# The experts' weights of each token, broadcast to partitions by DMA through DRAM

## The edit

The table and its matmuls are gone. Once the weights of a sequence stand in `cT`, SyncE stores them to DRAM (16 KB) and reads them back with a partition stride of zero, so that each partition of a tile gets its expert's row of 512 weights; a tile with the border of two experts takes two such DMAs. The rows land in a ring of 8 tiles in SBUF, and VectorE multiplies by them from there. The experts fill exactly 11 tiles (8 x 176 = 11 x 128) and the shared expert the last three. The order of tiles is turned (`at_tile`), so that tiles 0 to 2 of a sequence are the shared expert's, and these aren't scaled. In the prologue the unpacking of the weights of tile 1 and the projection of tile 0 stand ahead of the router's product, and the ranking and the transposing of its result stand behind tile 0's product. The ones for the shared expert are no longer set, and the `lt` tile is filled from the table by DMA in place of a memset.

```diff
@@ -339,15 +339,12 @@
             add("c_recip")
             if moe:
                 add("router")
+                add("weights", 1)
+                add("project", 0)
                 opening("routerT")
+                add("project", 1)
                 opening("logits")
-                add("project", 0)
-                add("weights", 1)
                 opening("share")
-                add("project", 1)
-                add("table")
-                opening("rank")
-                opening("combine")
             else:
                 add("weights", 1)
         for t in tiles:
@@ -360,10 +357,12 @@
             if first and t + 2 < nt:
                 add("weights", t + 2)
             beside(t, 2)
-            if moe:
-                add("spread", t, ring=True)
             beside(t, 3)
             add("product", t)
+            if moe and tiles[0] == 0 and t == 0:
+                opening("rank")
+                opening("combine")
+                opening("even")
             beside(t, 4)
             if moe and tiles[-1] == nt - 1 and t in (8, 9):
                 add("next_center" if t == 8 else "next_norm")
@@ -409,6 +408,9 @@
     NT = -(-hidden // P)
     TW = 2 * D + D
     NSTAGE = 3
+    ROUTED = NE * DE // P
+    ROWS = 8
+    SHARED = NT - ROUTED
     prologue, opening, body, final, BEFORE, EXTRA, NMISC = feed_forward_steps(NT, moe is not None)
     LAST = NSEQ - 1
     with ExitStack() as ctx:
...
@@ -482,16 +483,18 @@
             eqm = m.sb("eqm", [P, TT, NE, NE])
             cnt = m.sb("cnt", [P, TT, NE])
             cmb = m.sb("cmb", [P, TT, 16])
-            cT = m.sb("cT", [P, 2, SEQ], F32R)
+            cT = m.sb("cT", [P, 2, SEQ])
+            c_dram = nc.dram_tensor(f"{tag}_weights_of_experts", [NSEQ, NE, SEQ], F32, kind="Internal").ap()
             r_loaded = m.sem("r_loaded")
-            spread_loaded = m.sem("spread_loaded")
             rh_done = m.sem("rh_done")
             rl_done = m.sem("rl_done")
             set_up = m.sem("set_up")
             exp_done = m.sem("exp_done")
             rt_link = m.sem("rt_link")
             cmb_ready = m.sem("cmb_ready")
-            cT_ready = m.sem("cT_ready")
+            hg_done = m.sem("hg_done")
+            cT_stored = m.sem("cT_stored")
+            row_landed = [m.sem(f"row_landed{j}") for j in range(0, ROUTED, 3)]
         SHARE_LINKS, RANK_LINKS = 4, 4
         RT_LINKS = SHARE_LINKS + RANK_LINKS
         block = ctx.enter_context(nc.Block())
@@ -506,6 +509,20 @@
 
         def weights_of(n, rows):
             return of(cT, n)[rows].rearrange("p a n -> p (a n)")
+
+        def owners(j):
+
+            cuts = [j * P] + [e * DE for e in range(NE) if j * P < e * DE < (j + 1) * P] + [(j + 1) * P]
+            return [(lo - j * P, hi - j * P, lo // DE) for lo, hi in zip(cuts, cuts[1:])]
+
+        def pieces(j):
+            return sum(len(owners(i)) for i in range(j - j % 3, min(j - j % 3 + 3, ROUTED)))
+
+        def routed(t):
+            return moe and t % NT >= SHARED
+
+        def routed_count(b, t):
+            return b * ROUTED + (t // NT * ROUTED + t % NT - SHARED)
 
         def everything(engine, section):
 
@@ -518,11 +535,7 @@
         @block.gpsimd
         def _(pool):
             if moe:
-                nc.gpsimd.memset(cT[:].bitcast(F32), 0.0).then_inc(set_up, 1)
-                nc.gpsimd.memset(lt[:], 0.0).then_inc(set_up, 1)
                 nc.gpsimd.memset(cmb[:], 0.0).then_inc(set_up, 1)
-                pool.wait_ge(set_up, 3)
-                nc.gpsimd.memset(cmb[:, :, NE:NE + 1], 1.0).then_inc(set_up, 1)
 
             def section(steps, b, item, n):
                 for kind, _, _ in steps:
@@ -548,11 +561,8 @@
                         act.wait_ge(w_loaded[t % NSTAGE], (t // NSTAGE + 1) * 16)
                         nc.scalar.activation(wh[:, t, :], stage[:, t % NSTAGE, :], ACT.Copy).then_inc(wh_done, 1)
                     if kind == "router":
-                        act.wait_ge(r_loaded, 32)
+                        act.wait_ge(r_loaded, 48)
                         nc.scalar.activation(router[0][:], router_raw[:], ACT.Copy).then_inc(rh_done, 1)
-                    if kind == "table":
-                        act.wait_ge(spread_loaded, 16)
-                        nc.scalar.activation(spread[:], spread_raw[:], ACT.Copy).then_inc(rh_done, 1)
                     if kind == "xT":
                         act.wait_ge(misc_ready, item + i + 1)
                         nc.scalar.activation(tile_of(xTh, n, args[0]), misc[i % 2][:], ACT.Copy).then_inc(xh_ready, 1)
@@ -567,8 +577,8 @@
                         nc.scalar.activation(sg[:, t % 2, :], gb[t % 2][:], ACT.Silu).then_inc(s_done, 1)
                     if kind == "high":
                         t, = args
-                        if moe:
-                            act.wait_ge(misc_free, item + last_item(steps, s, "spread", t) + 3)
+                        if routed(t):
+                            act.wait_ge(hg_done, routed_count(b, t) + 1)
                         else:
                             act.wait_ge(hf_done, b * NT + t + 3)
                         act.wait_ge(dn_done, b * NT + t + 1)
...
@@ -659,11 +669,9 @@
                         assert link_count == RT_LINKS
                     if kind == "combine":
                         bank = misc[i % 2]
-                        nc.vector.tensor_copy(weights_of(n, slice(0, 16)), bank[0:16, :]).then_inc(cT_ready, 1)
-                        dve.wait_ge(cT_ready, n + 1)
-                        nc.vector.tensor_tensor(weights_of(n, slice(32, 48)), bank[0:16, :],
-                                                weights_of(n, slice(0, 16)).bitcast(F32),
-                                                ALU.subtract).then_inc(misc_free, 1)
+                        if not isinstance(n, int) or n >= 2:
+                            dve.wait_ge(cT_stored, n * 16 - 16)
+                        nc.vector.tensor_copy(weights_of(n, slice(0, NE)), bank[0:NE, :]).then_inc(misc_free, 1)
                     if kind == "even":
                         nc.vector.memset(pause[:], 0.0).then_inc(misc_free, 1)
                     if kind == "low":
@@ -677,14 +685,15 @@
                         dve.wait_ge(u_ready, b * NT + t + 1)
                         if not isinstance(b, int) or t >= 2:
                             dve.wait_ge(hl_done, b * NT + t - 1)
-                        nc.vector.tensor_tensor(hf[:, t % 2, :], sg[:, t % 2, :], ub[t % 2][:],
+                        product = hf if routed(t) else hg
+                        nc.vector.tensor_tensor(product[:, t % 2, :], sg[:, t % 2, :], ub[t % 2][:],
                                                 ALU.mult).then_inc(hf_done, 1)
-                        if moe:
-                            c = last_item(steps, s, "spread", t)
-                            dve.wait_ge(misc_ready, item + c + 1)
+                        if routed(t):
+                            j = t % NT - SHARED
+                            dve.wait_ge(row_landed[j // 3], (b + t // NT + 1) * (16 * pieces(j)))
                             dve.wait_ge(hf_done, b * NT + t + 3)
-                            nc.vector.tensor_tensor(hg[:, t % 2, :], hf[:, t % 2, :], misc[c % 2][:],
-                                                    ALU.mult).then_inc(misc_free, 1)
+                            nc.vector.tensor_tensor(hg[:, t % 2, :], hf[:, t % 2, :], rows[:, j % ROWS, :],
+                                                    ALU.mult).then_inc(hg_done, 1)
                     if kind == "c_recip":
                         dve.wait_ge(c_loaded, 16)
                         nc.vector.reciprocal(tail["dcol"][:], tail["dcol"][:]).then_inc(c_recips, 1)
...
@@ -821,13 +828,6 @@
                         project(gb[t % 2], 0, t, whose).then_inc(g_ready, 1)
                         pe.wait_ge(hf_done, b * NT + t + 1)
                         project(ub[t % 2], KD, t, whose).then_inc(u_ready, 1)
-                    if kind == "spread":
-                        t, = args
-                        whose = n if t % NT < AHEAD else b
-                        if t % NT == 0:
-                            pe.wait_ge(misc_free, item + last_item(steps, s, "combine") + 3)
-                        nc.tensor.matmul(bank[:], spread[:, t % NT * P:(t % NT + 1) * P], weights_of(whose, slice(0, P)),
-                                         start=True, stop=True).then_inc(misc_ready, 1)
                     if kind == "down":
                         t, = args
                         first, last = t % NT == 0, t % NT == NT - 1
@@ -853,12 +853,37 @@
 
         @block.sync
         def _(sp):
+            def store_weights(n):
+
+                first = 0 if n == 0 else n * NMISC + BEFORE + EXTRA * (n > 1) - NMISC
+                steps = prologue if n == 0 else opening if n == 1 else body
+                sp.wait_ge(misc_free, first + last_item(steps, len(steps), "combine") + 3)
```

(39 more changed lines are left out.)

## What the kernel has to compute

```python
def _L0_ffn_ref(x, W_router, We_gate, We_up, We_down, Ws_gate, Ws_up, Ws_down):
    shared = jax.nn.silu(x @ Ws_gate) * (x @ Ws_up) @ Ws_down
    scores = jax.nn.softmax(x @ W_router, axis=-1)
    topk_vals, topk_idx = jax.lax.top_k(scores, TOP_K)
    onehot = jax.nn.one_hot(topk_idx, E, dtype=x.dtype)
    combine = jnp.einsum('bsk,bske->bse', topk_vals, onehot).reshape(b * s, E)
    xf = x.reshape(b * s, d)
    h = jax.nn.silu(jnp.einsum('td,edh->eth', xf, We_gate)) * jnp.einsum('td,edh->eth', xf, We_up)
    y_all = jnp.einsum('eth,ehd->etd', h, We_down)
    routed = jnp.einsum('etd,te->td', y_all, combine)
    return routed.reshape(b, s, d) + shared
...
x = x + _layernorm(_L0_attn_ref(_layernorm(x), ...))
x = x + _layernorm(_L0_ffn_ref(_layernorm(x), ...))
x = x + _layernorm(_L1_attn_ref(_layernorm(x), ...))
x = x + _layernorm(_L1_ffn_ref(_layernorm(x), ...))
```

## Baseline

| What | Value |
|---|---|
| median of three runs | 2036.28 us |
| the profiled execution, its own time | 2040.33 us |
| its span in the profile | 2038.5 us |
| TensorE busy, over the span | 1851.9 us (91%) |
| VectorE busy | 1318.4 us (65%) |
| ScalarE busy | 1112.7 us (55%) |
| GpSimd busy | 906.6 us (44%) |
| mean granted TensorE clock | 0.964 |
| spreading matmuls (L829) | 56, the first at 1001.6 us, the last at 1262.8 us |
| VectorE's scaling by their results (L686) | 56, 687 ns each |
| DMA | 67.41 MB, mean 33 GB/s |

### Profiler output for the unedited kernel

How to read it: one execution, slowest core, us unless ns; L and a number is a source line. 1 busy time by engine, 2 the same in 40 slices (tenths; PEclk the granted TensorE clock), 3 DMA queues, 4 the chain that set the end, 5 groups by cost and what they waited for, 6 DMA issues and landing times. The chain is left out here.

```text
span 2038.5 us, 28338 instructions
## 1 busy us (share of the span) xinstructions
PE 1851.9 (91%) x8031; PEld 1337.1 (66%) x8031; DVE 1318.4 (65%) x3087; ACT 1112.7 (55%) x2102; POOL 906.6 (44%) x757
## 2 busy tenths in 40 slices
PE   5889889999898999898799999899999999997997
PEld 3666666666666666665577877777667667664776
DVE  5666766767667667764476765567657666644665
ACT  2686667777677667766433232256456465564221
POOL 3476646767577656765100000155446345442000
PEclk8899999999999999998899999799999999998999
DMA  2001101110111001111410012000000000003000
GB/s 99 22 28 38 33 24 51 39 42 29 50 38 44 28 27 53 33 33 33 122 38 1 1 41 87 1 2 18 11 18 23 7 17 21 17 12 88 12 22 21
DMA packets 37755, 67.41 MB, mean 33 GB/s; under 512 B 13808, under 2 KB 16496, under 8 KB 37104
## 3 DMA queue, kind: packets, MB, share of 16 engines
q1 hardware_dynamic: 37616, 65.77, 10.3%
HBM read 62.46 MB, written 2.88 MB: 32 GB/s over the span
## 5 line engine op out<-in xcount | busy, mean ns | idle before, releaser
L1429 POOL TENSOR_TENSOR a_probs_l<-a_probs,a_probs_h 128x512 fp32r<-128x512 f32 x320 | 427.5, 1342 | 279.2 <-ACT a_probs L1500 162.2
L1429 POOL TENSOR_TENSOR lent_high<-a_probs,lent_high 128x512 fp32r<-128x512 f32 x160 | 207.3, 1296 | 255.2 <-ACT a_probs L1500 154.3
L1500 ACT ACTIVATE a_probs<-a_score 128x512 f32<-128x512 f32 x480 | 286.1, 596 | 26.0 <-POOL lent_high L1429 22.6
L1498 ACT ACTIVATE a_probs_h<-a_score 128x512 fp32r<-128x512 f32 x320 | 191.9, 600 | 198.3 <-PE a_score L1877 194.2
L567 ACT ACTIVATE f_sg<-f_gate 128x512 f32<-128x512 f32 x88 | 52.7, 598 | 272.0 <-PE f_gate L755 271.9
L1498 ACT ACTIVATE lent_high<-a_score 128x512 fp32r<-128x512 f32 x160 | 96.0, 600 | 152.0 <-PE a_score L1877 150.8
L1671 DVE CUSTOM_DVE_ANT_0 a_misc<-a_misc,layer_mask_row 128x384 f32<-128x384 f32 (+1 forms) x256 | 154.6, 645 | 28.2 <-PE a_misc L1846 24.4
L1877 PE MATMUL a_score<-a_qa,a_keyh 128*128 128x512 f32 x320 | 138.3, 432 | 32.4 <-ACT a_probs L1500 27.5
L1846 PE MATMUL a_misc<-a_keyh,a_qa 128*128 128x512 f32 (+3 forms) x512 | 158.8, 391 | 8.1 <-DVE a_mcol L1671 8.1
L1509 ACT ACTIVATE a_drow<-a_pv 1x512 f32<-1x512 f32 x192 | 113.2, 589 | 96.6 <-PE a_pv L1890 92.8
L1890 PE MATMUL a_pv<-a_probs_h,a_Vh 128*128 128x512 f32 x320 | 149.0, 466 | 5.0 <-POOL a_probs_l L1429 4.1
(11 more groups left out here) (258 smaller groups left out, 4741.8 us busy)
## 6 DMA issues: line engine op xcount, KB each, us to landing
a_rtile<-a_recips SPq DMA_DIRECT2D x120, 128.0 KB, 2.9
f_stage<-in_f_weights SPq DMA_DIRECT2D x22, 384.0 KB, 3.5
a_wq_raw<-in_a_query SPq DMA_DIRECT2D x16, 512.0 KB, 3.7
t_wo<-in_a_out SPq DMA_DIRECT2D x16, 512.0 KB, 3.6
t_wo<-a_recips SPq DMA_DIRECT2D x56, 128.0 KB, 2.9
a_rowsums<-a_drow SPq DMA_DIRECT2D x192, 2.0 KB
t_out<-a_recips SPq DMA_DIRECT2D x4, 512.0 KB, 6.2
t_out<-in_a_wo SPq DMA_DIRECT2D x1, 2048.0 KB, 8.0
```

What stands on the lines that cost most here:

```text
L1429: nc.gpsimd.tensor_tensor(probs_l[:, i % 2, :], probs[:, i % WHOLE, :], probs_h[:, i % 3, :].bitcast(F32), ALU.subtract).then_inc(lows_rea ...
L1498: nc.scalar.activation(probs_h[:, i % 3, :], score[i % 2][:], ACT.Exp, scale=scale)
L1500: nc.scalar.activation(probs[:, i % WHOLE, :], score[i % 2][:], ACT.Exp, scale=scale).then_inc(probs_ready, 1)
```

## Forecast, written ahead of the run

The prediction took TensorE, busy 50.00 of 50.00 us in the first feed forward, as the bound. Its terms, -12.9 for the matmuls, +1.5 for the start and +1 for the weight queue, summed to -10.4, so 2026 us, range 2018 to 2036.

## Timing with the edit

New time over old: 0.9941, so faster.

Nine runs of the changed kernel have a median of 2020.21 us (2009.19 to 2029.51); nine of the kernel before (the first three among them) 2032.81 us (2027.71 to 2036.43). The ratio is 0.9941, with a 95% interval from 0.9915 to 0.9967: by the ratio 12 us less, between 7 and 17. The profiled execution took 2027.39 us, its span is 2025.6 us.

The account below looks back on a forecast made before the run.

Parts of the forecast that it names:

- The pitch, not the duration, was the price: First feed forward: a matmul of 512 columns costs its pitch, about 0.23 us, where TensorE has no gap.
- The saving: First feed forward on TensorE: the 56 spreading matmuls leave the path, 56 x 0.23 = 12.9 us less.
- the store and the broadcasts hide: Feed-forward sequences: store, five issues and landing take about 9 us, hidden behind 12.4 us of three shared-expert tiles.
- The way to the other side: Store and rows take 18 us, VectorE delays TensorE 5 to 6 us in four sequences: +22, about 2048 us.
- the new start costs 1 to 2 us at tile 2: Prologue: ranking behind tile 0's product puts tile 2 at 1003 to 1005 us, 1 to 2 us later; summed as +1.5.
- the queue of weights costs 1 us by waiting for the store: First feed forward: the DMA queue that loads weights now waits for the store, about +1 us.
- the two false terms: The added costs in the sum: +1.5 us for the new start and +1 us for the weight queue.
- The base: Whole kernel before the change: the starting time, median 2036.28 us of three runs, from which 10.4 us was taken.

## Review

### Why the prediction was right, and where its steps weren't

**The main cause is the pitch of 56 matmuls in a stage that TensorE fills.** The first feed forward took 289.3 and 289.1 us in two traces before and 275.8 and 276.5 us in two after, 13.0 us less, and 56 x 0.233 = 13.0. Of these, 12.1 us lie in the full stretch, with 51 of the matmuls (51 x 0.233 = 11.9), and 0.9 us in the prologue, which by itself scatters by 0.5. With one matmul of each tile issued twice in the changed kernel, 56 in all, it took 288.7 and 288.5 us again, 12.4 us more, and the whole time was 1.0039 and 1.0003 times that of the kernel before. About 0.6 us of the 13.0 isn't the pitch by this; the transposes that waited for a PSUM bank which the spreading matmuls shared are the likely place, and that wasn't tried alone. The saving was forecast as 12.9 us, from two windows up to 1150 us in which TensorE was busy for 50.00 of 50.00 us; the same holds in the trace before for the two from 1150 to 1250.

**The pitch, not the duration, was the price.** The records give 0.388 us for a spreading matmul; 56 of those would be 21.7 us, which isn't what was gained. A tile's period went from 4.43 to 4.20 us.

**That the store and the broadcasts hide, right, in the first sequence only just.** The chain of store, five issues and landing was put at 9 us, against 12.4 us that the three tiles of the shared expert take. From the start of VectorE's copy of the weights, the first group of rows landed after 7.8 to 8.0 us in the second to fourth sequence, and its first product came after 17.4 to 17.5: more room than forecast. In the first sequence it landed after 9.5 and 10.0 us in the two traces, and the product came after 10.8 and 10.0: less room, a margin of 1.3 and 0.05 us. TensorE waited for none of them, but in the second trace there was nothing left over, which the forecast, with one figure for all four sequences, didn't see. The way to the other side was a chain of 18 us that costs 5 to 6 us in each of four sequences, 22 us in all. From these distances, an estimate: 18 us would have held VectorE up by about 0.5 us in three sequences and by 7 to 8 us in the first, about 9 us in all.

**That the new start costs 1 to 2 us at tile 2, wrong.** It was argued that the ranking, now behind tile 0's product, holds up TensorE. The ranking's last step was 1.3 us later from first trace to first, and 2.6 us later from second to second, but the term left out what vanished behind it: before, the ranked weights still had to pass the wait for the table's copy, two VectorE steps for the rounded part and the remainder, and two spreading matmuls, 3.8 us in all from the last step of the ranking to tile 2, against 1.2 us after. Tile 2 came 21.9 and 22.0 us after the first transpose of `xn` in two traces before, and 20.7 and 22.0 us in two after: 1.2 us earlier from first trace to first and the same from second to second, where 1 to 2 us later was forecast. With the prologue put back into its old order it came at 20.8 us and the stage took 275.8 us, as with the new order; with the ranking alone moved back it came at 22.0. One trace each, so a difference of less than about 1 us between the orders stays open; no cost shows.

**That the queue of weights costs 1 us by waiting for the store, wrong.** The weights that the store and the rows delayed, those of tiles 6 to 11, took 5.0 to 7.5 us to land in place of 3.1 to 3.3, but TensorE shows no wait for them from tile 2 on. The term was 0. Without the two false terms the sum is -13, where it was forecast as -10.4.

**The base was 3.5 us too high.** The predicted 2026 us was 10.4 less than the median of three runs, 2036.28; nine runs gave 2032.81. Both errors point the same way: the saving was put at 10.4 us where the medians differ by 12.6, which made the time too high by 2.2 us, and the base added 3.5. The measured 2020.21 us is within the range of 2018 to 2036, near its lower end. That range reached from 18 us less to no change at all, so that the whole time fell into it says little for the steps; the 13.0 us in the stage, given back by the 56 matmuls, say more. The ratio of 0.9941 says faster, by more than 0.5% at its middle, with 0.5% inside its interval.

### What to carry to other kernels

A matmul that only moves data costs a full pitch where TensorE has no gap: look for windows with TensorE busy to the hundredth before taking such matmuls out, and price them by the distance between starts, not by the duration in the record. A small table needed on all partitions can come by a broadcasting DMA if its first use is some tiles behind its last step; count the store, the issues one by one and the landing against that distance, for each sequence by itself: here 9.5 us of margin in the later ones and 0.05 to 1.3 us in the first. When the whole time scatters by 1%, read the verdict on a stage from the stretch of the trace that holds it: here the stage repeated within 0.7 us and its full part within 0.15 us, while single runs differed by up to 20 us.

### What the runs showed that I had not expected

The scatter lies in the stages with gaps. In eight traces of five kernels, the first transpose behind the first attention, which is the same code in all, came anywhere from 972.1 to 981.9 us, and the second took 615.8 to 623.1 us. Everything from the second attention's left-over projection to the end took 145.0 to 145.4 us. The feed forward's full stretch repeated within 0.15 us for one kernel. The clock goes with it: by the clock records, the low level was granted for 64.9 to 71.7 us in the two traces that reached the feed forward by 972.5 us, and for 75.1 to 85.3 us in the other six. In the second attention it was 27.3 to 36.6 us where that took 615.8 to 617.3 us, and 39.7 to 44.4 us where it took 619.3 to 623.1.

One difference of the kind can be seen right behind the feed forward. In equal code, a group of 32 of the second attention's folds has a granted clock of 0.50 in one trace and of 0.91 in the other (timeline). The first trace of the kernel before:

```profile
1281.29 6.93 PE L1758 MATMUL a_pv<-lent_raw 128*128 128x64 f32 x32
```

Its second trace:

```profile
1280.85 4.04 PE L1758 MATMUL a_pv<-lent_raw 128*128 128x64 f32 x32
```

In the prologue, where TensorE had stood idle for some us, a matmul of 512 columns had a pitch of 0.427 us, which is 512 cycles at 1.2 GHz; in the full stretch, at a granted clock of 1.00, it was 0.233 us and not the 0.213 us of 512 cycles at 2.4 GHz. What holds it back by 9% at the higher level wasn't tried.
